# GpSimd's additions of attention weights, each in two halves of two heads on their own chains of waits

**Trace summary.** One profiled execution on the slowest core, in us unless ns is written; L12 is line 12 of the kernel. 1 busy time (PEld: TensorE's weight loads), 2 busy tenths in 40 slices (PEclk: granted clock), 3 DMA queues, 4 the chain that ended last, 5 costly groups with the idle time before them and its releaser, 6 DMA issues. The chain is left out here.

```text
span 3774.2 us, 53803 instructions
## 1 busy us (share of the span) xinstructions
PE 3732.4 (99%) x20274; PEld 2380.4 (63%) x20274; DVE 2526.6 (67%) x2919; ACT 1993.1 (53%) x3865; POOL 2888.1 (77%) x1101
## 2 busy tenths in 40 slices
PE   8999999999999999999999999999999999999999
PEld 7999888655555555555555555555555555547887
DVE  4444444387777777777777777777777777735676
ACT  2222222146666666676666666666666666661111
POOL 1111111259999999999999999999999999994565
PEclk9999999979999999999999999999999999999999
DMA  5545567337677677676676677677767767677774
GB/s 204 204 178 204 185 235 242 111 72 152 145 158 151 143 159 149 147 156 149 148 155 150 146 154 152 147 152 151 153 147 156 152 142 162 153 173 210 195 199 135
DMA packets 297275, 611.14 MB, mean 162 GB/s; under 512 B 132064, under 2 KB 169056, under 8 KB 264512
## 3 DMA queue, kind: packets, MB, share of 16 engines
q0 software_dynamic: 57760, 335.98, 39.7%
q1 hardware_dynamic: 236000, 265.54, 26.0%
q10 hardware_dynamic: 3264, 6.29, 0.4%
HBM read 243.98 MB, written 96.35 MB: 90 GB/s over the span
## 5 line engine op out<-in xcount | busy, mean ns | idle before, releaser
L1057 DVE TENSOR_REDUCE half_max<-score 128x1 f32<-128x800 f32 (+1 forms) x2048 | 1923.4, 987 | 652.7 <-PE score L912 643.0
L832 POOL TENSOR_TENSOR sum_pool<-sum_pool,weights 128x2048 f32<-128x2048 f32 x446 | 2142.6, 4804 | 30.9 <-ACT weights L1116 3.0
L1116 ACT ACTIVATE weights<-logit 128x512 f32<-128x512 f32 (+1 forms) x3328 | 1700.5, 611 | 704.7 <-PE logit L957 652.0
L957 PE MATMUL logit<-qk_store 98*128 98x512 f32 (+1 forms) x3328 | 1186.0, 424 | 4.2 <-ACT weights L1116 2.0
L912 PE MATMUL score<-qk_store 96*128 96x400 f32 (+1 forms) x4096 | 1150.2, 368 | 11.8 <-issue 8.2
L912 PEld LDWEIGHTS score<-qk_store 96*128 96x128 f32 x4096 | 717.9, 191 | 391.6 <-DVE half_max L1057 200.2
L957 PEld LDWEIGHTS logit<-qk_store 98*128 98x128 f32 (+1 forms) x3328 | 607.1, 185 | 399.6 <-ACT weights L1116 262.0
L967 PE MATMUL mixed<-weights,v_sb 128*32 128x512 f32 x6656 | 823.2, 602 | 0.0
L967 PEld LDWEIGHTS mixed<-weights,v_sb 128*32 128x32 f32 x6656 | 170.9, 109 | 361.8 <-issue 282.0
L832 POOL TENSOR_TENSOR sum_pool<-weights 128x2048 f32<-128x2048 f32 x64 | 294.7, 4605 | 62.1 <-ACT weights L1116 61.1
L548 POOL DMA_DIRECT2D q_parts<-mask_store x128 | 68.6, 540 | 301.5 <-DVE mask_store L501 154.5
(11 more groups left out here) (88 smaller groups left out, 2596.5 us busy)
## 6 DMA issues: line engine op xcount, KB each, us to landing
weights<-weights POOLq DMA_DIRECT2D x191, 1024.0 KB, 7.9
sum_pool<-weights POOLq DMA_DIRECT2D x63, 1024.0 KB, 7.0
qk_store<-q_parts SPq DMA_DIRECT2D x192, 256.0 KB, 3.9
qk_store<-k_parts SPq DMA_DIRECT2D x192, 200.1 KB, 7.1
q_parts<-mask_store POOLq DMA_DIRECT2D x128, 256.0 KB, 2.6
mask_store<-in_mask_Bx1xSxS_ff SPq DMA_DIRECT2D x32, 800.5 KB, 7.6
rows<-in_ctx SPq DMA_DIRECT2D x24, 1024.0 KB, 5.2
rows<-in_x SPq DMA_DIRECT2D x16, 1024.0 KB, 5.8
```

The source lines that it names most:

```text
L832: nc.gpsimd.tensor_tensor(sum_pool[s % 2][0:w], first[0:w], weights[buffer(s, st)][0:w], ALU.add).then_inc(pool_added, 1)
L957: last = nc.tensor.matmul(bank[0:w, :], k_sb[s][:, keys], q_sb[s][:, h, :], start=True, stop=not masked, skip_group_check=masked)
L1057: nc.vector.tensor_reduce(half_max[m // NROW % 2][:, k % G, k // G, j:j + 1], score[j][:, :, 0:HALVES[j][2]], mybir.AxisListType.XY, ALU.m ...
L1116: nc.scalar.activation(weights[buffer(s, st)][0:w, h, :], logit[u % BANKS][0:w, :], ACT.Exp).then_inc(exp_done, 1)
```

**Starting point.**

- median of three runs: 3776.23 us (3775.29 to 3780.36)
- the profiled execution, its span: 3775.84 us, 3774.2 us
- busy over the span: PE, DVE, ACT, POOL: 3732.4, 2526.6, 1993.1, 2888.1 us
- busy from 2000 to 2500 us: PE, DVE, ACT, POOL: 499.85, 371.41, 338.19, 492.30 us
- additions at L832: 446 that read `sum_pool`, mean 4804 ns; 64 first ones, mean 4605 ns

**Reference program.**

```python
q = hidden_state @ Wq + bq
k = encoder_hidden_state @ Wk + bk
v = encoder_hidden_state @ Wv + bv
...
scores = jnp.einsum('bkgld,bksd->bkgls', q, k) * scale
scores = scores + encoder_attention_mask[:, :, None, :, :]
attn = jax.nn.softmax(scores, axis=-1)
out = jnp.einsum('bkgls,bksd->bkgld', attn, v)
out = out.transpose(0, 3, 1, 2, 4).reshape(b, l, H)
out = out @ Wo + bo
x = out + hidden_state
...
return (x - mu) * jax.lax.rsqrt(var + EPS) * gamma + beta
```

**Modification.** Each addition becomes two, of heads 0 and 1 and of heads 2 and 3, 128x1024 elements each. A half waits for ScalarE's exponentials of its own two heads (`heads.stop` of them in the tile). From the second addition on, half 0 waits for half 0 of the addition before and half 1 for half 1 of it, so the semaphore `pool_added` counts two to an addition, and whoever waits on it (merge, last denominators, ScalarE's reuse of a buffer) waits for both halves.

```diff
-                pool.wait_ge(exp_done, quad * (QUAD * ST * G) + (s * ST + st + 1) * G)
                 if n == 0:
                     pool.wait_ge(denom_done, step + 1)
                     first = weights[buffer(s, POOL[0])]
                 else:
-                    pool.wait_ge(pool_added, step * NPOOL + n)
                     first = sum_pool[s % 2]
-                nc.gpsimd.tensor_tensor(sum_pool[s % 2][0:w], first[0:w], weights[buffer(s, st)][0:w], ALU.add).then_inc(pool_added, 1)
+                for half in range(2):
+                    heads = slice(half * G // 2, (half + 1) * G // 2)
+                    pool.wait_ge(exp_done, quad * (QUAD * ST * G) + (s * ST + st) * G + heads.stop)
+                    if n:
+                        pool.wait_ge(pool_added, 2 * (step * NPOOL + n - 1) + half + 1)
+                    nc.gpsimd.tensor_tensor(sum_pool[s % 2][0:w, heads], first[0:w, heads], weights[buffer(s, st)][0:w, heads], ALU.add).then_inc(pool_added, 1)
...
-                pool.wait_ge(pool_added, step * NPOOL + NPOOL)
+                pool.wait_ge(pool_added, 2 * (step * NPOOL + NPOOL))
...
-                pe.wait_ge(pool_added, (NSTEP - 1) * NPOOL + sum(st < LATE for st in POOL[1:]))
+                pe.wait_ge(pool_added, 2 * ((NSTEP - 1) * NPOOL + sum(st < LATE for st in POOL[1:])))
...
-                            act.wait_ge(pool_added, quad * (QUAD * NPOOL) + (before * NPOOL + max(POOL.index(old), 1)))
+                            act.wait_ge(pool_added, 2 * (quad * (QUAD * NPOOL) + (before * NPOOL + max(POOL.index(old), 1))))
```

**Estimate beforehand.** The prediction took GpSimd's chain of additions to pace the attention step. Gains of 0.16, 0.17 and 0.2 us against 0.4 us lost gave about -0.13 us a step, 8 us less over 64 steps: 3768 us, range 3720 to 3825 us.

**After the run.** Slower: a run takes 0.67% more time than it did.

The kernel with the divided additions takes 3802.71 us, median of 4 runs (3801.91 to 3804.26), against 3775.76 us for the kernel before, median of 4: a ratio of 1.0067, 95% interval 1.0055 to 1.0079, 27 us slower. The forecast was 3768 us.

The account below looks back on a forecast made before the run.

Parts of the forecast that it names:

- That GpSimd paces the step: Attention stage: GpSimd, busy 492.30 of 500 us, sets the step; what its additions gain or lose, the step gains or loses.
- The sum of GpSimd's terms: All gains and losses of GpSimd's additions in one attention step: about -0.13 us a step, over 64 steps 8 us less.
- Additions that follow another addition gain 0.04 us each: Additions waiting for the preceding sum: two halves take 4.70 us in place of 4.74.
- Four such additions in a step: Four of a step's eight GpSimd additions were counted as following another addition, gaining some 0.16 us a step together.
- That its wait would go: A step's first addition needs only two heads of its second tile, so the 0.17 us wait before it goes.
- Additions behind a DMA issue: Four additions a step starting within a DMA issue pay the second half's fixed cost: up to 0.1 us each, 0.4 lost.
- Halves that run closer, 0.2 us more gain: Halves that nothing holds up may run closer than in the busy output stage: some 0.2 us more gained a step.
- The strongest way to the other side: GpSimd's fixed cost not hidden: 0.14 us more in each of 512 additions, 3848 us; slower by over 0.2% got 0.32.

**Why the prediction was wrong.**

**The main cause.** GpSimd's own work in a step of attention grew from some 40.5 us to 41.1 us, while the rest of the step needs 40.7 us and gains nothing from a faster GpSimd. (In the steps laid side by side it was 40.71 us before, of which 0.20 us was idle, and 41.10 us after, without idle time.) Over the 62 steps from the first merge of the two sums to the last the median went from 40.71 to 41.07 us: 0.36 us each, some 22 us of the 29.7 us that these steps lost. The other 8 us or so lie in eight longer steps, told below. The main cause is shown from both sides: with all additions divided, but a quarter of the last one's columns left out, the kernel was back at 3775.19 us, ratio 0.9994; with no addition divided and a scratch fill of 400 columns more on GpSimd, it took 3790.34 us, 0.36% more.

**That GpSimd paces the step: half wrong.** The prediction read so from GpSimd's busy share of 98%, its few short waits, and ScalarE's waits of 47.3 us for its sums. But the step has two limits at nearly the same length, and GpSimd was 0.20 us below the other. With 0.71 us of idle time made on it the step stayed at 40.7 us, though ScalarE's waits for it were gone. So a gain on GpSimd could not be had at all, and a loss counted only beyond 0.20 us. The forecast of 8 us less stood on a path that was closed; this is the step that failed first. The sum of GpSimd's terms failed too: the forecast was 0.13 us less a step, and in the steps laid side by side it was 0.39 us more, by the terms that follow.

**Additions that follow another addition gain 0.04 us each: right in size for three of the four.** A stretch with one addition behind a DMA issue grew by 0.15 us when divided, but a stretch with a second addition behind that one by 0.10 us only: the follower gave back 0.05 us. The third, just before the two sums are merged, went from 4.72 to 4.67 us from end to end, on average over the steps that are not among the long ones. The Trainium skill, page "GPSIMD Engine Reference", section 2.1, bears on this: completion "gates whatever *waits on the instruction's semaphore*", and the next GpSimd instruction is not held back. The trace agrees: whole additions ended 4.71 us apart where the second waited for the first (2065.73 to 2070.44 us before), and 4.53 us where it did not (2071.33 to 2075.86 us in the kernel with the fill).

**Four such additions in a step: one too many.** The first addition of a step reads two tiles of weights and no earlier sum. Its 0.15 us of idle time was a wait for ScalarE; without that it takes the 4.53 us, and as two halves it took 4.65 us (2077.16 to 2081.81 us). It was counted as a small gain and lost 0.12 us. That its wait would go (0.17 us forecast, 0.20 us found) was right, but this is the slack named above.

**Additions behind a DMA issue: the right sign, sized too small.** The prediction allowed up to 0.10 us each. One such addition and the DMA issue that follows it took 5.47 us whole and 5.62 us divided, 0.15 us more, with no wait left there to hide. With only these four divided the kernel took 3814.13 us, slower than with all eight divided, and its median step was 41.11 us. This is the largest single term, 0.6 us a step against 0.4 us.

**Halves that run closer, 0.2 us more gain: this failed.** The stretch between two DMA issues with two additions, one behind an issue and one behind an addition, went from 10.15 to 10.25 us. Four halves with nothing to hold them up ended 2.35 us apart, no closer than the 2.40 less 0.05 us that the prediction had already counted. No run shows the 0.2 us.

**The strongest way to the other side was named, but too dear.** It was that an instruction's fixed cost is not hidden, priced at 0.14 us for each of 512 divided additions, 3848 us, by a pair of additions 2.44 us apart in the output stage. For five of a step's eight additions this is what happened, at 0.12 to 0.15 us each. The three that had waited for their neighbour did not pay it, and idle time took 0.20 us of what was lost.

**How 0.4 us became waits of several us.** GpSimd fell behind. Its 1 MB accumulating transfers then fell later against the shift rows, which TensorE needs to begin a step: in the kernel before, the rows' DMA was issued a median of 4.35 us behind the end of GpSimd's latest DMA issue; in the change, 3.5 us. The rows took up to 5.3 us to land in place of 3.9, and TensorE's waits for them rose from 11.7 us to 47.5 us between 1000 and 3300 us. After the longest one TensorE ran some 10 us at half the clock, GpSimd itself then stood for 2.67 us, and that step took 43.97 us. This looks like the cause and is a quarter of the loss at most: with the shift rows issued some 10 us earlier no such wait was left between 1000 and 3300 us, ScalarE waited 133.5 us for GpSimd instead, the median step was 41.04 us, and the kernel took 3797.55 us, 0.60% more than before. The 62 steps were 7.5 us shorter so than in the change; the times of the two kernels, 0.60% and 0.67% above the kernel before, lie too close to tell that part from none.

What sets the 40.7 us of the rest of the step was not tried and stays open.

**What to carry to other kernels.**

Before an instruction is divided to hide a wait, look at what precedes each one: only those that now wait for their neighbour can gain, and here a DMA issue or the lack of a dependence had hidden the wait for five of eight, which then paid 0.12 to 0.15 us each. An engine busy for 98% with hardly a wait, and with others waiting for it, need not be the limit: a second limit may lie just above it (0.2 us here), so that a loss shows and a gain does not. Whether it does can be tried by taking a little work off that engine and timing the step. When a new long wait appears, take the wait away and time the kernel before calling it the cause.

**What was not expected of the hardware.**

In these traces records of GpSimd overlap when neighbours don't wait for each other: a half that ends 2.35 us after the last is recorded with a mean of 4025 ns, and the merge's DMA issue with a median of 2265 ns in place of 866. So the distances between ends were summed here, and not the durations. The Trainium skill, page "Perfetto Trace Analysis", section "Per-instruction lifecycle: what the profiler-reported window actually captures", tells to take GpSimd's instructions by the spacing of starts. Here the trace agrees that the durations mislead, but starts moved with the queue too: three DMA issues of one step start 11.29 and 9.95 us apart (2048.48, 2059.77, 2069.72 us) and end 10.25 and 10.28 us apart, around the same work of four halves each. The ends were the steadier measure.

A fill of 400 columns between a DMA issue and an addition, recorded at 1.07 us in the timeline, lengthened the step by far less: 0.19 us (40.92 us against 40.73 us) beside the 0.20 us that idle time absorbed.
